# One projection per rotary product instead of two, with products, values and roots in another order

## The chip, the cores and the metric

The kernel runs on one core of one Trainium2 chip. Its time is the device time of one launch in microseconds. Before the change: median 518.13 us of 3 runs (517.62 to 519.33). Engines are named TensorE (PE in the profile, its weight loads PEld), VectorE (DVE), ScalarE (ACT), GpSimd (POOL) and SyncE (SP, which here only issues transfers).

## The reference

One pre-norm transformer layer in float32 on 16 sequences of 256 tokens, width 128: attention with 16 heads of 8 and rotary embedding, then a mixture of experts (one shared, eight routed, top 2, inner width 256).

```python
def apply_rope(x, rope):
    x1 = x[..., ::2]; x2 = x[..., 1::2]
    ang = rope[..., ::2]
    c, s = (jnp.cos(ang), jnp.sin(ang))
    o1 = x1 * c - x2 * s
    o2 = x1 * s + x2 * c
    return jnp.stack((o1, o2), axis=-1).reshape(x.shape)
...
q = (x @ Wq + bq).reshape(B, S, H, Dh).transpose(0, 2, 1, 3)
k = (x @ Wk + bk).reshape(B, S, H, Dh).transpose(0, 2, 1, 3)
v = (x @ Wv + bv).reshape(B, S, H, Dh).transpose(0, 2, 1, 3)
q = apply_rope(q, rope); k = apply_rope(k, rope)
scores = jnp.einsum('bhqd,bhkd->bhqk', q, k) / math.sqrt(Dh)
attn = jax.nn.softmax(scores, axis=-1)
out = jnp.einsum('bhqk,bhkd->bhqd', attn, v)
out = out.transpose(0, 2, 1, 3).reshape(B, S, d)
return out @ Wo + bo
...
x = x + attention(_layernorm(x))
x = x + experts(_layernorm(x))
```

## The kernel before

The program is written engine by engine. Each engine has its own instruction list, in the order in which the code issues it, and semaphores (named ..._ok) join the lists. A wait holds everything behind it on its engine.

The first 330 us are the attention stage: a loop `run(iteration)` over i = -2 to 17 that each engine runs through. In iteration i five stages of five sequences are worked on at once: the front of sequence f = i + 2 (normalised tokens transposed, projected, rotated, split), the row maxima of the scores of sequence i + 1, scores and exponentials of sequence i, the tail (output projection, residual) of i - 1, and second normalisation and gate logits of i - 2. With all five present (i = 2 to 13) the iterations are alike. Afterwards come routing, the shared expert, the expert tiles and the combination of rows; the change doesn't touch these.

The steps that the change and the prediction speak of, in iteration i:

- TensorE: 16 slots. Slot u has `unit(u)`, one 96 x 512 score matmul for the maxima (L1075, into one of two PSUM banks, so it waits until VectorE has reduced unit u - 2), and `head(u)`, two score matmuls (L1093, into one of three banks: it waits for the exponential three heads back). Between them stand `front_tokens` (L1136), `queries` and `keys` (`project`, L1100: for each, one matmul with the weights and one with the weights whose neighbouring columns are swapped), `values` (L1162), four groups of probabilities times values (`heads`, L1044), transposes of the unnormalised output (`rows_0`, `rows_1`, L1106), of the attention (L1195), the output projection (L1205) and the second tokens (L1218). `rows_0` waits for ScalarE's copy of UT, `rows_1` for its copy of the values, the output projection for its copy of the transposed attention.
- VectorE: 16 maxima (`reduce`, L795), and between maxima 3 and 5 the rotary products: `rope_mul` multiplies the projection plus bias by the cosine (L805) and the swapped projection plus its bias by the signed sine (L807). Queries come before maximum 4, keys before maximum 5; rq_ok and rk_ok tell GpSimd. Later in the iteration come the division by the softmax sum, residual, statistics, and the splitting of the maxima.
- GpSimd: two `root` calls (L356 to L361: variance to the power -0.5 and the bias of a normalisation; rs2_ok for sequence i - 2, rs1_ok for sequence i + 3), `rotate` (L406: cosine plus sine part), `low_part` (L411), `add_bias` (L399) and four times `pad_keys` (L417, L420), each of which waits for the transfers that stack its group of heads.
- ScalarE: 16 slots with one exponential each (L513), and between them other steps at fixed slots. It has to run through them in this order:

```python
if slot == 5 and front:
    hi_part()
if slot == 6 and tail:
    evac_heads(i - 1, 1)
if slot == 6 and front and tail:
    values_evac()
if slot == 8 and gates:
    second_apply()
if slot == 9 and more and (i != -2):
    first_apply()
if slot == 11 and tail:
    att_evac()
```

`hi_part` (L523) waits for `rotate`, `second_apply` and `first_apply` (both L481) for rs2_ok and rs1_ok, `att_evac` is L551.
- SyncE: behind the high part and the low part it issues 12 transfers of 64 KB that stack high and low parts into QK for `pad_keys`.

Of the kernel before, what the change touches and what calls it, by code (L numbers as in the profile page):

```python
# [5 lines left out]
ALU = mybir.AluOpType  # L6
# [52 lines left out]
def layer_kernel(nc, x, w_att, b_cols, bo, Wg, w_up, w_down, const, out, xs, ys):  # L59
    with ExitStack() as ctx:  # L60
# [8 lines left out]
        wraw = sb("wraw", [P, 6, D])  # L69
        wg = sb("wg", [P, NE])  # L70
        bcol = sb("bcol", [P, 5])
# [181 lines left out]
        def _(sp):  # L253
# [6 lines left out]
            sp.dma_start(wraw[:, 0:4, :], w_att[:, 0:4 * D].rearrange("p (n d) -> p n d", n=4)).then_inc(wqk_ld, 16)  # L260
            sp.dma_start(bcol[:, :], b_cols).then_inc(bcol_ld, 16)
            load_tokens(1)
            sp.dma_start(wraw[:, 4:6, :], w_att[:, 4 * D:6 * D].rearrange("p (n d) -> p n d", n=2)).then_inc(ld, 16)
# [4 lines left out]
            def iteration(i, ph, has):  # L268
# [5 lines left out]
                if front:  # L274
# [4 lines left out]
                    def stack(g, r):  # L279

                        q, k = ((0, 2), (1, 2), (0, 3))[r]
                        sp.dma_start(QK[32 * r:32 * r + 32, pf, :, g, :].bitcast(F32),
                                     flat[32 * g:32 * g + 32, q:k + 1:k - q, :].bitcast(F32)).then_inc(qk_ok[g], 16)
# [63 lines left out]
        def _(pool):  # L347
# [304 lines left out]
        def _(dve):  # L652
# [23 lines left out]
            dve.tensor_scalar(bv_wide, ones, bcol[:, 4:5], None, ALU.mult).then_inc(bv_ok, 1)  # L676
# [106 lines left out]
            def iteration(i, ph, has):  # L783
# [15 lines left out]
                def rope_mul(n, wait, bank_, done):  # L799
# [229 lines left out]
        def _(pe):  # L1029
# [26 lines left out]
            def iteration(i, ph, has):  # L1056
# [98 lines left out]
                def values():  # L1155
# [5 lines left out]
                    for a in range(TT):  # L1161
                        last = mm(ps[:, PM, a * P:(a + 1) * P], xnT[:, a * P:(a + 1) * P], wraw[:, 4, :],  # L1162
                                  start=True, stop=True)
                    last.then_inc(v_ok, 1)
                    if i == -2:
                        pe.wait_ge(bv_ok, 1)
                        mm(ps[:, SA, 0:D], bv_wide, wraw[:, 5, :], start=True, stop=True).then_inc(bw_ok, 1)
# [30 lines left out]
                def output():  # L1198
# [5 lines left out]
                    for a in range(TT):  # L1204
                        last = mm(ps[:, PM, a * P:(a + 1) * P], attT[:, a * P:(a + 1) * P], wraw[:, 5, :],  # L1205
# [175 lines left out]
def constants():  # L1381
# [6 lines left out]
    for p in range(P):  # L1388
        a = ang[:, (p % DH) // 2]
        c[p, C_ROPE:C_ROPE + S] = np.cos(a)  # L1390
        c[p, C_ROPE + S:C_ROPE + 2 * S] = np.sin(a) if p % 2 else -np.sin(a)
        c[p, C_IDENT + p] = 1.0
        for g in range(G):
            if p < KA:
                c[p, C_MASK + g * J + p % 32 // DH] = 1.0
# [44 lines left out]
```

## Time and profile before

| | |
|---|---|
| median of 3 runs | 518.13 us (517.62 to 519.33) |
| the profiled execution | 517.29 us, its span 515.5 us |
| TensorE busy | 476.6 us, 92% of the span |
| VectorE busy | 374.8 us, 73% |
| GpSimd busy | 346.2 us, 67% |
| ScalarE busy | 300.4 us, 58% |
| chain that ended last | TensorE 35% of the span, VectorE 5% |

Busy times are sums over the span. The timeline rows below give for each engine its instructions in order of time: start, time from first start to last end, engine, line and operation, what it writes and reads with the shape, and the count of like instructions merged into the row. A bracket says how long the engine stood idle before, and which engine and line ended that. One float32 matmul leaves two records, so "x4" at L1100 are two matmuls. Starts can lie before the end of the row ahead, as the next instruction of an engine may begin under the tail of the last.

### The profile page before, as it was taken

How to read it: one execution, taken by the hardware profiler on the slowest of the kernel's cores; microseconds unless marked ns; L12 is line 12 of the kernel's file. 1: busy time of each engine (PE TensorE's matmuls, PEld its weight loads, DVE VectorE, ACT ScalarE, POOL GpSimd, SP SyncE). 2: the span in 40 equal slices, each digit the busy share in tenths (PEclk: the TensorE clock that was granted, in tenths of full speed). 3: DMA queues.
4: the chain of work that ended last, by engine and by line, in shares of the span. 5: the costliest groups of instructions: out<-in, count | busy, mean ns of one | idle time of the engine just before them, and what ended most of it. 6: DMA issues, size and time to landing. Idle time of an engine off the chain costs nothing. (4 is left out here: it accounts for less than half of the span.)

```text
span 515.5 us, 11910 instructions
## 1 busy us (share of the span) xinstructions
PE 476.6 (92%) x3711; PEld 376.1 (73%) x3711; DVE 374.8 (73%) x919; ACT 300.4 (58%) x738; POOL 346.2 (67%) x567
## 2 busy tenths in 40 slices
PE   4589999999999999999999699598999999999994
PEld 3346777777777777777777466357999999999663
DVE  5388688888888788887888888246766568767446
ACT  2115668767776886787687468333555555555310
POOL 4695887688678767777885406777777277067771
PEclk9659999999999999999999899789999999999998
DMA  5442154323223322634232001113444455344532
GB/s 156 100 105 53 41 173 139 91 64 96 58 70 75 94 60 59 208 95 125 65 71 52 18 2 40 40 53 97 132 143 134 123 139 141 91 133 124 153 94 76
DMA packets 55917, 48.73 MB, mean 95 GB/s; under 512 B 7345, under 2 KB 50481, under 8 KB 55857
## 3 DMA queue, kind: packets, MB, share of 16 engines
q1 hardware_dynamic: 51760, 39.58, 28.4%
q0 software_dynamic: 4096, 8.40, 5.6%
q8 instruction: 32, 0.52, 0.5%
q14 instruction: 29, 0.23, 0.1%
HBM read 16.36 MB, written 17.43 MB: 66 GB/s over the span
## 5 line engine op out<-in xcount | busy, mean ns | idle before, releaser
L795 DVE TENSOR_REDUCE MX<-ps 128x2 f32<-128x512 f32 x256 | 169.4, 686 | 48.1 <-PE ps L1075 45.8
L513 ACT ACTIVATE PR<-ps 128x512 f32<-128x512 f32 x256 | 147.6, 601 | 65.1 <-PE ps L1093 63.5
L1075 PE MATMUL ps<-KZ,QK 96*128 96x512 f32 x256 | 119.3, 472 | 12.5 <-DVE MX L795 7.9
L1093 PE MATMUL ps<-QK,KZ 128*128 128x256 f32 x512 | 114.2, 307 | 0.5 <-ACT PR L513 0.4
L1093 PEld LDWEIGHTS ps<-QK,KZ 128*128 128x128 f32 x512 | 91.1, 191 | 29.9 <-issue 18.1
L389 POOL DMA_INDIRECT PR<-ys,SLOT x64 | 63.3, 990 | 42.8 <-DMA ys<-late 23.3
L1337 PE MATMUL ps<-tok,VX 128*128 128x128 f32 x680 | 90.0, 275 | 2.1 <-DVE VX L988 2.0
L420 POOL TENSOR_SCALAR KZ<-QK,cst 128x256 fp32r<-128x256 f32 x192 | 89.4, 488 | 0.0
L1337 PEld LDWEIGHTS ps<-tok,VX 128*128 128x128 f32 x680 | 82.6, 192 | 2.8 <-DVE VX L988 2.8
L373 POOL DMA_INDIRECT xs<-XN,SLOT x64 | 63.1, 986 | 19.5 <-issue 19.5
L1044 PE MATMUL ps<-PR,VX 128*32 128x256 f32 x1024 | 74.2, 385 | 1.3 <-ACT PR L513 0.9
L1075 PEld LDWEIGHTS ps<-KZ,QK 96*128 96x128 f32 x256 | 50.6, 199 | 29.9 <-issue 12.4
L417 POOL TENSOR_TENSOR KZ<-QK,cst 128x256 fp32r<-128x256 f32 x64 | 39.7, 620 | 33.7 <-DMA QK<-HL 33.7
L625 ACT ACTIVATE VX<-ps 128x256 f32<-128x256 f32 x85 | 32.7, 385 | 50.6 <-PE ps L1337 46.0
L988 DVE COPY VX<-up_raw 128x512 f32 x85 | 39.0, 459 | 28.3 <-issue 16.4
L1349 PE MATMUL ps<-dn_raw,VX 128*128 x340 | 51.9, 276 | 0.3 <-DVE VX L978 0.3
L1044 PEld LDWEIGHTS ps<-PR,VX 128*32 128x32 f32 x1024 | 31.3, 109 | 24.1 <-issue 11.1
L1349 PEld LDWEIGHTS ps<-dn_raw,VX 128*128 128x128 f32 x340 | 44.7, 192 | 0.5 <-issue 0.5
L978 DVE TENSOR_TENSOR VX<-VX,ps 128x256 f32<-128x256 f32 x85 | 35.6, 419 | 12.0 <-ACT VX L625 10.3
L1100 PE MATMUL ps<-late,wraw 128*128 128x256 f32 x128 | 35.9, 408 | 2.2 <-ACT late L501 2.2
L406 POOL TENSOR_TENSOR rcs<-rcs 128x512 f32<-128x512 f32 x16 | 20.4, 1272 | 19.3 <-DVE rcs L807 19.3
L1100 PEld LDWEIGHTS ps<-late,wraw 128*128 128x128 f32 x128 | 26.0, 205 | 6.8 <-ACT late L501 2.9
(118 smaller groups left out, 636.6 us busy)
## 6 DMA issues: line engine op xcount, KB each, us to landing
QK<-HL SPq DMA_DIRECT2D x192, 64.0 KB, 2.0
HL<-xs SPq DMA_DIRECT2D x27, 192.0 KB
ys<-late SPq DMA_DIRECT2D x27, 192.0 KB
xs<-XF SPq DMA_DIRECT2D x8, 512.0 KB, 3.5
up_raw<-in_w_up SPq DMA_DIRECT2D x9, 256.0 KB, 2.9
out<-X SPq DMA_DIRECT2D x8, 256.0 KB, 2.9
QK<-QK SPq DMA_DIRECT2D x16, 96.0 KB, 2.2
xs<-XF SPq DMA_DIRECT2D x3, 448.0 KB, 3.9
```

Source lines behind the costliest of these rows:

```text
L373: pool.indirect_dma_start(out=xs[g][:, :], in_=XN2[:, t, :], in_offset=None, out_offset=bass.IndirectOffsetOnAxis(ap=SLOT[:, t, k:k + 1].b ...
L389: pool.indirect_dma_start(out=Y[:, t % NY, k, :], out_offset=None, in_=ys[g][:, :], in_offset=bass.IndirectOffsetOnAxis(ap=SLOT[:, t, k:k ...
L417: pool.tensor_tensor(KZ[:, pf, g, 0, :], QK[:, pf, 1, g, :].bitcast(F32), mask(g, 0).broadcast_to([P, S]), op=ALU.mult)
L420: last = pool.tensor_scalar(KZ[:, pf, g, j, :], QK[:, pf, 1, g, :].bitcast(F32), mask(g, j), 1.0, ALU.mult, ALU.mult)
L513: act.activation(PR[:, h % 8, :, :], ps[:, SB + (pb + h) % 3, :].rearrange("p (a t) -> p a t", a=TT), ACT.Exp, scale=SCALE).then_inc(ex_ok, 1)
L795: dve.tensor_reduce(MX[:, qt, 2 * hp:2 * hp + 2], ps[:, SA + u % 2, :].rearrange("p (h k) -> p h k", h=2), op=ALU.max, axis=AX.X).then_inc ...
L1044: last = mm(ps[32 * j:32 * j + 32, PU, (g % 2) * S:(g % 2 + 1) * S], VX[:, pb, kt, G * g + j, :], PR[:, (G * g + j) % 8, kt, :], start=kt ...
L1075: mm(ps[:, SA + u % 2, :], QK[0:KA, pa, 0, g, qt * P:(qt + 1) * P], KZ[0:KA, pa, g, j:j + 2, :], start=True, stop=True).then_inc(sa_ok, 1)
L1093: last = mm(ps[:, SB + (pb + h) % 3, kt * S:(kt + 1) * S], KZ[:, pb, g, j, kt * P:(kt + 1) * P], QK[:, pb, 0, g, :], start=True, stop=True)
L1100: last = mm(ps[:, PM + bank_, s * S:(s + 1) * S], w, xnT[:, :], start=True, stop=True)
L1337: last = mm(ps[:, UP + i % NUP, q * P:(q + 1) * P], WB[i % 3][:, q * P:(q + 1) * P], XT[:, i % 3, :], start=True, stop=True)
L1349: last = mm(ps[:, TD + i % NTD, 0:D], THID[:, i % 3, v * P:(v + 1) * P], dn_flat[:, bass.ds((e + 1) * (FH * D) + v * D, D)], start=v == 0, ...
```

## The change

The columns of the query and key weights are arranged anew: all first elements of the rotary pairs in partitions 0 to 63, all second ones in 64 to 127, heads of a group interleaved. The swapped projections are then not needed: the sine product reads the other half of the same projection. It becomes two instructions on 64 partitions each, which read from one half and write to the other. The biases, the cosine and sine tables, the masks and the source of the stacking transfers (every fourth partition) follow the new arrangement. The products stand two by two between maxima 3, 4, 5 and 6. The values are projected one slot later. From i = 1 on GpSimd computes the roots after the low part. ScalarE's code is not changed.

```diff
-                                     flat[32 * g:32 * g + 32, q:k + 1:k - q, :].bitcast(F32)).then_inc(qk_ok[g], 16)
+                                     flat[g:P:G, q:k + 1:k - q, :].bitcast(F32)).then_inc(qk_ok[g], 16)
...
-                if gates:
-                    if i >= 3:
-                        pool.wait_ge(xn2_ok, i - 2)
-                    root(i - 2, mv2, rstd2, nbias2, mvs2, rr2, rs2)
-                if -1 <= i < NB - 3:
-                    pool.wait_ge(xn_ok, i + 3)
-                    first_root(i + 3)
+                def roots():
+                    if gates:
+                        if i >= 3:
+                            pool.wait_ge(xn2_ok, i - 2)
+                        root(i - 2, mv2, rstd2, nbias2, mvs2, rr2, rs2)
+                    if -1 <= i < NB - 3:
+                        pool.wait_ge(xn_ok, i + 3)
+                        first_root(i + 3)
+
+                if not front or i < 1:
+                    roots()
...
                     rotate(f)
                     low_part(f)
+                if front and i >= 1:
+                    roots()
                 if front and (i != -2):
                     add_bias(f)
...
-                    dve.scalar_tensor_tensor(rc[:, n, :], ps[:, PM + bank_, 0:S], bcol[:, 2 * n:2 * n + 1],
+                    dve.scalar_tensor_tensor(rc[:, n, :], ps[:, PM + n, 0:S], bcol[:, n:n + 1],
                                              rope[:, 0, :], op0=ALU.add, op1=ALU.mult)
-                    dve.scalar_tensor_tensor(rs[:, n, :], ps[:, PM + bank_, S:2 * S], bcol[:, 2 * n + 1:2 * n + 2],
-                                             rope[:, 1, :], op0=ALU.add, op1=ALU.mult).then_inc(done, 1)
+
+                def rope_sin(n, half):
+
+                    h = P // 2
+                    there, here = slice(half * h, half * h + h), slice(h - half * h, P - half * h)
+                    ins = dve.scalar_tensor_tensor(rs[there, n, :], ps[here, PM + n, 0:S], bcol[here, n:n + 1],
+                                                   rope[here, 1, :], op0=ALU.add, op1=ALU.mult)
+                    if half:
+                        ins.then_inc((rq_ok, rk_ok)[n], 1)
...
                 if front_first:
-                    rope_mul(0, q_ok, 0, rq_ok)
-                    rope_mul(1, k_ok, 1, rk_ok)
+                    for n, ready in enumerate((q_ok, k_ok)):
+                        rope_cos(n, ready); rope_sin(n, 0); rope_sin(n, 1)
...
-                if front and not front_first:
-                    rope_mul(0, q_ok, 0, rq_ok)
+                here = front and not front_first
+                if here:
+                    rope_cos(0, q_ok); rope_sin(0, 0)
                 reduce(4)
-                if front and not front_first:
-                    rope_mul(1, k_ok, 1, rk_ok)
-                reduce(5); reduce(6); reduce(7)
+                if here:
+                    rope_sin(0, 1); rope_cos(1, k_ok)
+                reduce(5)
+                if here:
+                    rope_sin(1, 0); rope_sin(1, 1)
+                reduce(6); reduce(7)
...
                 def project(n, bank_, done):
-                    for s, w in enumerate((wraw[:, 2 * n, :], wraw[:, 2 * n + 1, :])):
-                        last = mm(ps[:, PM + bank_, s * S:(s + 1) * S], w, xnT[:, :], start=True, stop=True)
-                    last.then_inc(done, 1)
+                    mm(ps[:, PM + bank_, 0:S], wraw[:, n, :], xnT[:, :], start=True, stop=True).then_inc(done, 1)
...
                 head(4)
+                unit(5); head(5)
                 if scores:
                     values()
-                unit(5); head(5)
                 unit(6); head(6)
```

VectorE in a steady iteration, from maximum 2 on. L795 and L801 are the maxima, MX their tile, rcs the products (ps the projections, bcol the biases, cst the tables). Before:

```order
L795 TENSOR_REDUCE MX<-ps 128x2 [waits sa_ok] x2
L805 SCALAR_TENSOR_TENSOR rcs<-ps,bcol,cst 128x256 [waits lo_ok,q_ok]
L807 SCALAR_TENSOR_TENSOR rcs<-ps,bcol,cst 128x256
L795 TENSOR_REDUCE MX<-ps 128x2 [waits sa_ok]
L805 SCALAR_TENSOR_TENSOR rcs<-ps,bcol,cst 128x256 [waits k_ok]
L807 SCALAR_TENSOR_TENSOR rcs<-ps,bcol,cst 128x256
L795 TENSOR_REDUCE MX<-ps 128x2 [waits sa_ok] x7
```

And after, at the same place:

```order
L801 TENSOR_REDUCE MX<-ps 128x2 [waits sa_ok] x2
L811 SCALAR_TENSOR_TENSOR rcs<-ps,bcol,cst 128x256 [waits lo_ok,q_ok]
L818 SCALAR_TENSOR_TENSOR rcs<-ps,bcol,cst 64x256
L801 TENSOR_REDUCE MX<-ps 128x2 [waits sa_ok]
L818 SCALAR_TENSOR_TENSOR rcs<-ps,bcol,cst 64x256
L811 SCALAR_TENSOR_TENSOR rcs<-ps,bcol,cst 128x256 [waits k_ok]
L801 TENSOR_REDUCE MX<-ps 128x2 [waits sa_ok]
L818 SCALAR_TENSOR_TENSOR rcs<-ps,bcol,cst 64x256 x2
L801 TENSOR_REDUCE MX<-ps 128x2 [waits sa_ok] x6
```

Four products of 128 partitions have become two of 128 and four of 64, and the last two stand behind one more maximum.

GpSimd in a steady iteration, from the roots on. rstd and nbias are what a root computes, HL the high and low parts, KZ the padded keys. Before:

```order
L356 TENSOR_TENSOR rstd<-mv,epsilon 128x2 [waits mvs2,xn2_ok]
L357 TENSOR_TENSOR nbias<-mv,minus 128x2
L359 TENSOR_TENSOR rstd<-rstd,halves 128x2 [waits rr2]
L361 TENSOR_TENSOR nbias<-nbias,rstd 128x2 [waits rr2]
L356 TENSOR_TENSOR rstd<-mv,epsilon 128x2 [waits mv1,xn_ok]
L357 TENSOR_TENSOR nbias<-mv,minus 128x2
L359 TENSOR_TENSOR rstd<-rstd,halves 128x2 [waits rr1]
L361 TENSOR_TENSOR nbias<-nbias,rstd 128x2 [waits rr1]
L406 TENSOR_TENSOR rcs<-rcs 128x512 [waits rq_ok,rk_ok]
L411 TENSOR_TENSOR HL<-rcs,HL 128x2x256 [waits hi_ok]
L399 TENSOR_TENSOR X<-X,brow 128x256 [waits xn_ok]
L417 TENSOR_TENSOR KZ<-QK,cst 128x256 [waits qk_ok0]
```

And after:

```order
L406 TENSOR_TENSOR rcs<-rcs 128x512 [waits rq_ok,rk_ok]
L411 TENSOR_TENSOR HL<-rcs,HL 128x2x256 [waits hi_ok]
L356 TENSOR_TENSOR rstd<-mv,epsilon 128x2 [waits mvs2,xn2_ok]
L357 TENSOR_TENSOR nbias<-mv,minus 128x2
L359 TENSOR_TENSOR rstd<-rstd,halves 128x2 [waits rr2]
L361 TENSOR_TENSOR nbias<-nbias,rstd 128x2 [waits rr2]
L356 TENSOR_TENSOR rstd<-mv,epsilon 128x2 [waits mv1,xn_ok]
L357 TENSOR_TENSOR nbias<-mv,minus 128x2
L359 TENSOR_TENSOR rstd<-rstd,halves 128x2 [waits rr1]
L361 TENSOR_TENSOR nbias<-nbias,rstd 128x2 [waits rr1]
L399 TENSOR_TENSOR X<-X,brow 128x256 [waits xn_ok]
L417 TENSOR_TENSOR KZ<-QK,cst 128x256 [waits qk_ok0]
```

The eight instructions of the two roots have moved from ahead of the sum of the products to behind the low part.

## Rows read from the trace of the kernel before

**Rows 1.** Busy time by stretch, us: engines with instruction counts, granted clock, DMA share, GB/s.
```profile
108.00:134.00 26.00, 25.85 (x208) 19.77 (x207) 21.17 (x45) 18.76 (x40) 19.29 (x40) 1.00 0.23 57
324.00:328.00 4.00, 2.20 (x25) 1.19 (x14) 0.78 (x2) 1.50 (x4) 3.15 (x5) 1.00 0.11 36
```

**Rows 2.** Timeline of TensorE, one iteration; columns: start us, us, engine, line, operation.
```profile
88.21 0.38 PE L1136 MATMUL ps<-cst,tok 128*128 128x128 f32 x2
...
91.21 1.03 PE L1100 MATMUL ps<-late,wraw 128*128 128x256 f32 x4
91.89 0.59 PE L1093 MATMUL ps<-QK,KZ 128*128 128x256 f32 x2
...
95.28 0.49 PE L1075 MATMUL ps<-KZ,QK 96*128 96x512 f32 x1
...
97.75 0.40 PE L1093 MATMUL ps<-QK,KZ 128*128 128x256 f32 x2
...
102.22 0.64 PE L1205 MATMUL ps<-wraw,late 128*128 128x128 f32 x4
...
106.04 0.38 PE L1136 MATMUL ps<-cst,tok 128*128 128x128 f32 x2
```

**Rows 3.** The view of line L1136: durations in ns, first and last start.
```profile
L1136 PE MATMUL ps<-cst,tok x32: 271/272/447, 6.2 to 266.6; 128*128 128x128 f32 x32
```

**Rows 4.** Timeline of VectorE in the same iteration.
```profile
90.94 1.29 DVE L795 TENSOR_REDUCE MX<-ps 128x2 f32<-128x512 f32 x2 [1.14 <-PE ps L1075]
...
93.67 0.47 DVE L805 SCALAR_TENSOR_TENSOR rcs<-ps,bcol,cst 128x256 f32<-128x256 f32 x1
94.06 0.47 DVE L807 SCALAR_TENSOR_TENSOR rcs<-ps,bcol,cst 128x256 f32<-128x256 f32 x1
94.53 1.97 DVE L795 TENSOR_REDUCE MX<-ps 128x2 f32<-128x512 f32 x3
...
100.37 0.35 DVE L833 RECIPROCAL rden<-ps 128x32 f32<-128x32 f32 x1
100.75 0.42 DVE L837 TENSOR_TENSOR late<-ps,rden 128x256 f32<-128x256 f32 x1
```

**Rows 5.** Timeline of ScalarE in the same iteration.
```profile
95.91 0.63 ACT L523 ACTIVATE HL<-rcs 128x512 fp32r<-128x512 f32 x1 [0.54 <-POOL rcs L406]
...
98.62 0.90 ACT L481 ACTIVATE XN<-X,nbias,rstd 128x128 f32<-128x128 f32 x2
...
99.87 0.90 ACT L481 ACTIVATE tok<-X,nbias,rstd 128x128 f32<-128x128 f32 x2
...
101.70 0.39 ACT L551 ACTIVATE late<-ps 128x256 f32<-128x256 f32 x1
```

**Rows 6.** Timeline of GpSimd in the same iteration.
```profile
90.57 0.21 POOL L356 TENSOR_TENSOR rstd<-mv,epsilon 128x2 f32<-128x2 f32 x1
...
91.79 0.20 POOL L361 TENSOR_TENSOR nbias<-nbias,rstd 128x2 f32<-128x2 f32 x1
...
94.61 1.27 POOL L406 TENSOR_TENSOR rcs<-rcs 128x512 f32<-128x512 f32 x1 [1.28 <-DVE rcs L807]
96.62 1.29 POOL L411 TENSOR_TENSOR HL<-rcs,HL 128x512 fp32r<-128x512 f32 x1 [0.74 <-ACT HL L523]
97.87 0.73 POOL L399 TENSOR_TENSOR X<-X,brow 128x256 f32<-128x256 f32 x1
100.64 0.61 POOL L417 TENSOR_TENSOR KZ<-QK,cst 128x256 fp32r<-128x256 f32 x1 [2.04 <-DMA QK<-HL]
```

**Rows 7.** Timeline of iteration i = 1: TensorE, ScalarE.
```profile
52.15 0.38 PE L1136 MATMUL ps<-cst,tok 128*128 128x128 f32 x2
...
60.88 0.63 ACT L523 ACTIVATE HL<-rcs 128x512 fp32r<-128x512 f32 x1 [1.56 <-POOL rcs L406]
...
62.05 0.50 PE L1093 MATMUL ps<-QK,KZ 128*128 128x256 f32 x2 [0.18 <-ACT PR L513]
```

**Rows 8.** Timeline of VectorE at the start: the first keys' cosine product.
```profile
11.19 0.48 DVE L805 SCALAR_TENSOR_TENSOR rcs<-ps,bcol,cst 128x256 f32<-128x256 f32 x1 [0.83 <-PE ps L1100]
```

More of the change, by code:

```diff
@@ L68, in layer_kernel @@
         cst = sb("cst", [P, C_ALL])
-        wraw = sb("wraw", [P, 6, D])
+        wraw = sb("wraw", [P, 4, D])
         wg = sb("wg", [P, NE])
-        bcol = sb("bcol", [P, 5])
+        bcol = sb("bcol", [P, 3])
         brow = sb("brow", [P, D])
@@ L259, in _ @@
             sp.dma_start(cst[:, :], const).then_inc(cst_ld, 16)
-            sp.dma_start(wraw[:, 0:4, :], w_att[:, 0:4 * D].rearrange("p (n d) -> p n d", n=4)).then_inc(wqk_ld, 16)
+            sp.dma_start(wraw[:, 0:2, :], w_att[:, 0:2 * D].rearrange("p (n d) -> p n d", n=2)).then_inc(wqk_ld, 16)
             sp.dma_start(bcol[:, :], b_cols).then_inc(bcol_ld, 16)
             load_tokens(1)
-            sp.dma_start(wraw[:, 4:6, :], w_att[:, 4 * D:6 * D].rearrange("p (n d) -> p n d", n=2)).then_inc(ld, 16)
+            sp.dma_start(wraw[:, 2:4, :], w_att[:, 2 * D:4 * D].rearrange("p (n d) -> p n d", n=2)).then_inc(ld, 16)
             sp.dma_start(brow[:, :], bo.rearrange("(o d) -> o d", o=1).broadcast_to([P, D])).then_inc(ld, 16)
@@ L675, in _ @@
             dve.wait_ge(bcol_ld, 16)
-            dve.tensor_scalar(bv_wide, ones, bcol[:, 4:5], None, ALU.mult).then_inc(bv_ok, 1)
+            dve.tensor_scalar(bv_wide, ones, bcol[:, 2:3], None, ALU.mult).then_inc(bv_ok, 1)
             steps = [0]
@@ L797, in reduce, with rope_cos @@
                                       op=ALU.max, axis=AX.X).then_inc(mx_ok, 1)
-                def rope_mul(n, wait, bank_, done):
+                def rope_cos(n, wait):
                     f = i + 2
@@ L1161, in values @@
                     for a in range(TT):
-                        last = mm(ps[:, PM, a * P:(a + 1) * P], xnT[:, a * P:(a + 1) * P], wraw[:, 4, :],
+                        last = mm(ps[:, PM, a * P:(a + 1) * P], xnT[:, a * P:(a + 1) * P], wraw[:, 2, :],
                                   start=True, stop=True)
@@ L1166, in values @@
                         pe.wait_ge(bv_ok, 1)
-                        mm(ps[:, SA, 0:D], bv_wide, wraw[:, 5, :], start=True, stop=True).then_inc(bw_ok, 1)
+                        mm(ps[:, SA, 0:D], bv_wide, wraw[:, 3, :], start=True, stop=True).then_inc(bw_ok, 1)
                 def rows_0():
@@ L1204, in output @@
                     for a in range(TT):
-                        last = mm(ps[:, PM, a * P:(a + 1) * P], attT[:, a * P:(a + 1) * P], wraw[:, 5, :],
+                        last = mm(ps[:, PM, a * P:(a + 1) * P], attT[:, a * P:(a + 1) * P], wraw[:, 3, :],
                                   start=True, stop=True)
@@ L1388, in constants @@
     for p in range(P):
-        a = ang[:, (p % DH) // 2]
+        a = ang[:, p // G % (DH // 2)]
         c[p, C_ROPE:C_ROPE + S] = np.cos(a)
-        c[p, C_ROPE + S:C_ROPE + 2 * S] = np.sin(a) if p % 2 else -np.sin(a)
+        c[p, C_ROPE + S:C_ROPE + 2 * S] = np.sin(a) if p < P // 2 else -np.sin(a)
         c[p, C_IDENT + p] = 1.0
@@ L1394, in constants @@
             if p < KA:
-                c[p, C_MASK + g * J + p % 32 // DH] = 1.0
+                c[p, C_MASK + g * J + p % 16 // (DH // 2)] = 1.0
             elif (p - KA) // (2 * J) == g:
@@ L1409, with paired @@
     from concourse.bass_utils import run_bass_kernel_spmd
-    def swapped(a):
+    def paired(a):
         a = np.asarray(a)
-        return a.reshape(a.shape[:-1] + (a.shape[-1] // 2, 2))[..., ::-1].reshape(a.shape)
-    w_att = np.concatenate([np.asarray(L0_attn_Wq), swapped(L0_attn_Wq), np.asarray(L0_attn_Wk),
-                            swapped(L0_attn_Wk), np.asarray(L0_attn_Wv), np.asarray(L0_attn_Wo)], axis=1)
-    b_cols = np.stack([np.asarray(L0_attn_bq), swapped(L0_attn_bq), np.asarray(L0_attn_bk), swapped(L0_attn_bk),
-                       np.asarray(L0_attn_bv)], axis=1)
+        a = a.reshape(a.shape[:-1] + (G, J, DH // 2, 2))
+        return np.moveaxis(a, (-1, -3, -2, -4), (-4, -3, -2, -1)).reshape(a.shape[:-4] + (-1,))
+    w_att = np.concatenate([paired(L0_attn_Wq), paired(L0_attn_Wk), np.asarray(L0_attn_Wv), np.asarray(L0_attn_Wo)], axis=1)
+    b_cols = np.stack([paired(L0_attn_bq), paired(L0_attn_bk), np.asarray(L0_attn_bv)], axis=1)
     w1 = np.concatenate([np.asarray(L0_ffn_Ws1)[None], np.asarray(L0_ffn_We1)])
```

## The prediction

> **What bounds the kernel now.** I read the clock and the busy shares by stretch first, then the rows of TensorE in one iteration, then those of VectorE, ScalarE and GpSimd in the same iteration. In the attention stage TensorE is busy 25.85 of 26 us at a granted clock of 1.00, VectorE 21.17, ScalarE 18.76 [rows 1]. One iteration is one transpose of new tokens (L1136) to the next, 88.21 to 106.04: 17.83 us [rows 2]. The last such transpose stands at 266.6 [rows 3], exactly ten periods later, so the loop is strictly periodic and one iteration stands for the eleven with i = 2 to 12. TensorE hardly ever waits in it. Taken alone that says: take matmuls away and each iteration is shorter. The reader should see in the other engines' rows why I don't forecast that: VectorE, GpSimd and ScalarE form a chain beside TensorE that is late by almost nothing, and the change makes that chain longer by more than it takes from TensorE.
>
> The chain is: products of the rotary embedding (VectorE) -> their sum (GpSimd L406, 94.61 to 95.88) -> high part (ScalarE L523, 95.91) -> low part (GpSimd L411, 96.62) [rows 5, 6]. The high part stands in ScalarE's program between two exponentials, and ScalarE already stood idle 0.54 us for it. From 95.91 to the end of the copy of the transposed attention at 102.09 (L551, 101.70 + 0.39) ScalarE has no idle time at all [rows 5], and the output projection that reads this copy starts at 102.22 [rows 2]. So the slack of the output projection is 0.13 us.
>
> **The change on TensorE and VectorE.** Each iteration loses two of four 128x256 projections. The four-record group L1100 takes 91.21 to 91.89, 0.68 us for two matmuls, and there are two such groups: 0.34 us goes from each, 0.68 us in all [rows 2]. But in this stretch the maxima decide: unit 7 (the score matmul of the eighth maximum, 95.28) waits until the maximum of unit 5 has been taken (94.53 + 0.69 = 95.22) [rows 2, 4]. So what TensorE saves here is only turned into waiting for VectorE, unless VectorE gets there earlier.
>
> VectorE's order before: maxima 2, 3; cos and sin of the queries; maximum 4; cos and sin of the keys; maxima 5, 6, 7. After: maxima 2, 3; cos q, sin q first half; maximum 4; sin q second half, cos k; maximum 5; both halves of sin k; maxima 6, 7. A product costs 0.39 us to the next start (93.67 to 94.06), and lasts 0.47 to 0.48; a maximum costs 0.60 (two in 1.29 with the last lasting 0.69) [rows 4]. A half-product handles 64 partitions but the same 256 elements in each, so I take it at the price of a whole one. Ahead of maximum 5 there are four products as before. What is new is that the keys are complete only after maximum 5 and two more products. With tails overlapped as in the rows: 90.94 + 1.20 + 0.80 + 0.60 + 0.80 = 94.34 for maximum 5, then 0.60 + 0.40 + 0.47 = 95.81 for the last product's end, where before it was 94.06 + 0.47 = 94.53. That is 1.28 us later.
>
> The unknown is the handover. In all the rows a product starts 0.08 us before its predecessor ends; every one of those instructions reads and writes from the same first partition. The halves read from partition 64 and write from 0, or the reverse. Where an instruction must wait for its predecessor's end, as the multiply behind the reciprocal does (100.37 + 0.35 = 100.72, start 100.75), it starts 0.03 us after it [rows 4]. The difference is 0.11 us. Six handovers before the last product's end change halves (sin q first half, maximum 4, sin q second half, cos k, and the two halves of sin k): 0.66 us. I take them as paid, since no row shows an overlap between different partitions: the products are then 1.94 us late. The lower end is 1.28, and 0.5 if a half-product took 0.2 us instead of 0.4; the upper end is 2.6, if a handover costs twice as much.
>
> The page "VectorE: DVE Perf Modes" of the Trainium skill, section "Two Vector instructions with no wait between them", says that an instruction whose inputs or output start in another group of 32 partitions than the last ones in that memory is held until all earlier ones have finished. By that rule the six handovers are paid; no row of this trace has such a pair, so the trace neither confirms nor denies it. Without the rule the sum would be that of the first rival below.
>
> **Moved: GpSimd's roots.** Two roots (four instructions each) stood in the time in which GpSimd waited for the products: from 90.57 to 94.61 - 1.28 = 93.33, and then it was idle another 1.28 us [rows 6]. So they cost nothing. Now they start when the low part ends. The first (rs2, for the second normalisation, L481 to XN at 98.62) takes 1.42 us (90.57 to 91.99), both take 2.76 us. With the products 1.94 late the sum starts at 96.55, the high part at 97.85, the roots at 97.87 + 1.94 = 99.81, ready at 101.23 and 102.57. ScalarE would reach the second normalisation at 98.62 + 1.94 = 100.56 and now waits until 101.27: 0.71 us. The first normalisation (L481 to tok) follows 1.25 us behind, 102.52, and waits for 102.57, start 102.61. From there to the copy L551 it is 101.70 - 99.87 = 1.83 us, and 0.39 us for the copy: 104.83 [rows 5]. The output projection starts at 104.87 in place of 102.22.
>
> That is +2.65 us per iteration, and nothing gives it back: TensorE's program is in order, behind the output projection it is full as before, and the next round of products starts from TensorE's matmuls again. The 0.68 us that it saves are in this already, as waiting. The period becomes 20.5 us. Queued behind the moved roots are the bias add and the padded keys; these waited 2.04 us for their transfer anyway (100.64) [rows 6]. The roots fill that wait, the padded keys come about 2.7 us later, as much as the whole iteration is longer, so they stay early. The stacking transfers now read every fourth partition; number and size are the same, and they have the same cover. Values projected later: they need the first product pair complete (94.36), would block unit 5 where they stood, and now block unit 6, which has time until maximum 5 is done. I count 0.
>
> **A natural test of the chain.** In iteration i = 1 GpSimd was late by itself: the high part started 60.88 - 52.15 = 8.73 us into the iteration, against 95.91 - 88.21 = 7.70 in the steady one: 1.03 us late. Head 9's score matmul started 9.90 us in (with a recorded wait for ScalarE), against 9.54: 0.36 us late [rows 2, 5, 7]. That is what a queue with some 0.7 us of slack at that head gives; so lateness of the high part does reach TensorE.
>
> **The sum.** Eleven iterations at 2.65 make 29.2 us. Iteration 13 has no first normalisation: it pays the lateness and the first root but less behind it, about 1.4. Iterations 0 and 1 have fewer tasks on ScalarE; about 1 each. At the start VectorE waits for TensorE's projections (0.83 us before the product at 11.19) [rows 8], there the missing matmuls help: about -0.6 by the same rows. Sum +32 us. The profiled execution took 517.3 us, so 549.3; against the median of 518.1: 550.
>
> **Rivals.**
> 1. Tails overlap across halves: products 1.28 late. Output projection +2.65 - 0.66 = +2.0 per iteration: 11 x 2.0 + 1 = 23, so 541 us. For it: every row overlaps. Against: none of them changes partitions. The same time comes out if the handovers are paid but ScalarE doesn't feel the roots (11 x 1.9 + 2).
> 2. Half the partitions take half the time: products 0.5 late, output +1.2: 531 us. Against it: nothing in the trace; what speaks against it is only that the elements in each partition are unchanged.
> 3. Faster, the other side: ScalarE's queue swallows the lateness. TensorE then gains what VectorE gives at unit 7, 95.28 against 94.34 + 0.69 + 0.05 = 95.08: 0.2 us x 14, and about 1 at the start: 514 us. The point from which it decides is at the high part: up to about 0.4 us late, the heads' exponentials arrive in time. Natural test and the 0.13 us of slack at the output projection speak against it.
> 4. Longer: each handover costs twice as much or the strided transfers land later than the roots hide: above 557. The clock isn't a case: with TensorE busy only 2.20 of 4 us it was still granted 1.00 [rows 1].
>
> **Chances.** Forecast (544 to 556) 0.50; rival 1 (536 to 544) 0.25; rival 2 (525 to 536) 0.08; longer 0.07; faster 0.07, no difference 0.03. A measurement of this kernel tells apart about 0.3%, 1.6 us. The range leaves out the faster cases, the longer ones and part of rival 2: 530 to 557; faster 0.07, same 0.03, slower 0.90.
>
> **What would show it.** The steps: transpose to transpose of new tokens 20.5 us (19.9 for rival 1, 17.6 for rival 3); half-products at 0.47 us, starting behind, not before, their predecessor's end; the high part 9.6 us into the iteration with a ScalarE idle of over 2 us ahead of it, released by GpSimd's L406; ScalarE idle about 0.7 us before the second normalisation, released by GpSimd's root; TensorE waiting for ScalarE at heads 9 and 10 and at the output projection, and its busy share in the stage near 88%; GpSimd no longer waiting 2 us for the stacked keys. If the high part isn't later by more than 0.4 us, or ScalarE has its idle time elsewhere than there, the forecast is wrong in its base.

## The result: 550.6 us, 6.1% slower

The changed kernel takes 550.61 us (median of 4 runs, 549.02 to 551.17), the kernel before, run beside it, 518.73 (4 runs, 517.62 to 519.51). The ratio is 1.061, with an interval of 1.058 to 1.064. The profiled execution took 550.53 us, its span 548.7 against 515.5, so the trace has 33.2 us to account for.

Busy times of the whole span (first row), and the groups of the page's fifth part for the engines on the chain (columns as before: busy, mean ns, then idle time ahead and its releaser):

```profile
PE 482.1 (88%) x3647; PEld 366.2 (67%) x3647; DVE 397.5 (72%) x951; ACT 300.7 (55%) x738; POOL 345.1 (63%) x567
...
L406 POOL TENSOR_TENSOR rcs<-rcs 128x512 f32<-128x512 f32 x16 | 20.4, 1272 | 80.6 <-DVE rcs L818 80.6
...
L529 ACT ACTIVATE HL<-rcs 128x512 fp32r<-128x512 f32 x16 | 10.1, 631 | 57.4 <-POOL rcs L406 52.6
L818 DVE SCALAR_TENSOR_TENSOR rcs<-ps,bcol,cst 64x256 f32<-64x256 f32 x64 | 30.9, 483 | 1.4
```

A product on 64 partitions takes 483 ns, as much as one on 128: the half costs a whole. GpSimd's sum and ScalarE's high part now stand behind idle time of 80.6 and 57.4 us, each naming the engine ahead of it on the chain (GpSimd's is that long also because the roots no longer stand in it).

Where the 33.2 us are, by the starts of the transposes of new tokens (L1151, before L1136):

| part | before | after | difference | forecast |
|---|---|---|---|---|
| start, up to the first | 35.18 | 35.35 | +0.2 | -0.6 |
| iteration 0 | 16.97 | 19.62 | +2.65 | about +1 |
| iteration 1 | 18.21 | 19.14 | +0.9 | about +1 |
| iterations 2 to 12 | 11 x 17.83 | 11 x 20.43 | +28.6 | +29.2 |
| iteration 13 and all behind | 249.0 | 249.8 | +0.8 | +1.4 |

The first two rows swing from run to run with TensorE's granted clock; the section on the forecast comes back to this. The loop is again strictly periodic. Busy time by stretch, answering [rows 1]: three microseconds of iteration 0, and one steady iteration.

```profile
41.00:42.00 1.00, 0.25 (x2) 0.25 (x3) 0.94 (x3) 0.56 (x2) 0.00 (x0) 1.00 0.00 0
...
44.00:45.00 1.00, 0.31 (x2) 0.31 (x2) 1.00 (x2) 0.00 (x0) 1.00 (x1) 1.00 0.00 0
...
47.00:48.00 1.00, 1.00 (x5) 0.83 (x4) 0.38 (x1) 1.00 (x3) 0.86 (x2) 0.50 0.37 126
...
115.03:135.46 20.43, 18.36 (x149) 12.83 (x148) 16.39 (x35) 13.55 (x30) 13.39 (x28) 1.00 0.21 64
```

In the steady iteration TensorE is busy 18.36 of 20.43 us, 90%, at a full clock; in iteration 0 it was granted 0.50 for a while, behind stretches with little work. Its timeline in this iteration, answering [rows 2]:

```profile
115.03 0.38 PE L1151 MATMUL ps<-cst,tok 128*128 128x128 f32 x2
...
121.22 0.71 PE L1177 MATMUL ps<-wraw,late 128*128 128x128 f32 x4 [0.98 <-DVE rcs L818]
...
122.33 0.50 PE L1092 MATMUL ps<-KZ,QK 96*128 96x512 f32 x1
...
125.85 0.50 PE L1110 MATMUL ps<-QK,KZ 128*128 128x256 f32 x2 [0.68 <-ACT PR L519]
...
131.62 0.71 PE L1220 MATMUL ps<-wraw,late 128*128 128x128 f32 x4 [0.25 <-ACT late L557]
...
135.46 0.38 PE L1151 MATMUL ps<-cst,tok 128*128 128x128 f32 x2
```

The values (L1177) wait for a product, head 9 (125.85) for an exponential, the output projection (131.62) for ScalarE's copy: long waits where TensorE had hardly any. VectorE, answering [rows 4]:

```profile
117.77 1.29 DVE L801 TENSOR_REDUCE MX<-ps 128x2 f32<-128x512 f32 x2 [1.15 <-PE ps L1092]
118.98 0.47 DVE L811 SCALAR_TENSOR_TENSOR rcs<-ps,bcol,cst 128x256 f32<-128x256 f32 x1
119.47 0.49 DVE L818 SCALAR_TENSOR_TENSOR rcs<-ps,bcol,cst 64x256 f32<-64x256 f32 x1
119.97 0.69 DVE L801 TENSOR_REDUCE MX<-ps 128x2 f32<-128x512 f32 x1
120.69 0.48 DVE L818 SCALAR_TENSOR_TENSOR rcs<-ps,bcol,cst 64x256 f32<-64x256 f32 x1
121.20 0.48 DVE L811 SCALAR_TENSOR_TENSOR rcs<-ps,bcol,cst 128x256 f32<-128x256 f32 x1
121.60 0.68 DVE L801 TENSOR_REDUCE MX<-ps 128x2 f32<-128x512 f32 x1
122.31 0.98 DVE L818 SCALAR_TENSOR_TENSOR rcs<-ps,bcol,cst 64x256 f32<-64x256 f32 x2
```

Add each duration to its start. Behind 118.98 + 0.47 = 119.45 the half-product starts at 119.47; behind 119.96 the maximum at 119.97; behind 120.66 the next half at 120.69. Only the queries' cosine product (118.98, ahead of 117.77 + 1.29 = 119.06) and maximum 5 (121.60, ahead of 121.68), which keep their predecessor's partitions, start ahead of its end, as the products and maxima did before. ScalarE and GpSimd, answering [rows 5, 6]:

```profile
124.68 0.63 ACT L529 ACTIVATE HL<-rcs 128x512 fp32r<-128x512 f32 x1 [3.78 <-POOL rcs L406]
...
128.05 0.88 ACT L487 ACTIVATE XN<-X,nbias,rstd 128x128 f32<-128x128 f32 x2 [0.52 <-POOL nbias L361]
...
129.45 0.88 ACT L487 ACTIVATE tok<-X,nbias,rstd 128x128 f32<-128x128 f32 x2
...
131.20 0.37 ACT L557 ACTIVATE late<-ps 128x256 f32<-128x256 f32 x1
```

```profile
123.38 1.27 POOL L406 TENSOR_TENSOR rcs<-rcs 128x512 f32<-128x512 f32 x1 [5.98 <-DVE rcs L818]
...
127.82 0.20 POOL L361 TENSOR_TENSOR nbias<-nbias,rstd 128x2 f32<-128x2 f32 x1
...
129.16 0.20 POOL L361 TENSOR_TENSOR nbias<-nbias,rstd 128x2 f32<-128x2 f32 x1
...
130.00 0.62 POOL L417 TENSOR_TENSOR KZ<-QK,cst 128x256 fp32r<-128x256 f32 x1
```

The roots stand behind the low part; each normalisation starts when its root is ready (127.82 + 0.20, 129.16 + 0.20); the padded keys (130.00) no longer wait for their transfer.

### The profile page after: what moved, and what is told of

Its sections match the earlier page's. It is cut to its first block and busy times, and to the rows that moved or that the text cites. A ratio compares the mean times of both kernels' runs of the same rounds, so it can differ in the third digit from the quotient of the medians.

```text
span 548.7 us, 11814 instructions
## 1 busy us (share of the span) xinstructions
PE 482.1 (88%) x3647; PEld 366.2 (67%) x3647; DVE 397.5 (72%) x951; ACT 300.7 (55%) x738; POOL 345.1 (63%) x567
## 5 line engine op out<-in xcount | busy, mean ns | idle before, releaser
L801 DVE TENSOR_REDUCE MX<-ps 128x2 f32<-128x512 f32 x256 | 170.0, 687 | 55.8 <-PE ps L1092 52.1
L519 ACT ACTIVATE PR<-ps 128x512 f32<-128x512 f32 x256 | 144.4, 596 | 47.5 <-PE ps L1110 46.0
L1092 PE MATMUL ps<-KZ,QK 96*128 96x512 f32 x256 | 120.7, 478 | 12.2 <-DVE MX L801 8.5
L1110 PE MATMUL ps<-QK,KZ 128*128 128x256 f32 x512 | 118.0, 315 | 11.7 <-ACT PR L519 11.7
L1110 PEld LDWEIGHTS ps<-QK,KZ 128*128 128x128 f32 x512 | 88.2, 191 | 49.3 <-ACT PR L519 24.1
L406 POOL TENSOR_TENSOR rcs<-rcs 128x512 f32<-128x512 f32 x16 | 20.4, 1272 | 80.6 <-DVE rcs L818 80.6
L529 ACT ACTIVATE HL<-rcs 128x512 fp32r<-128x512 f32 x16 | 10.1, 631 | 57.4 <-POOL rcs L406 52.6
L818 DVE SCALAR_TENSOR_TENSOR rcs<-ps,bcol,cst 64x256 f32<-64x256 f32 x64 | 30.9, 483 | 1.4
```

The source lines that it names most:

```text
L519: act.activation(PR[:, h % 8, :, :], ps[:, SB + (pb + h) % 3, :].rearrange("p (a t) -> p a t", a=TT), ACT.Exp, scale=SCALE).then_inc(ex_ok, 1)
L801: dve.tensor_reduce(MX[:, qt, 2 * hp:2 * hp + 2], ps[:, SA + u % 2, :].rearrange("p (h k) -> p h k", h=2), op=ALU.max, axis=AX.X).then_inc ...
L1092: mm(ps[:, SA + u % 2, :], QK[0:KA, pa, 0, g, qt * P:(qt + 1) * P], KZ[0:KA, pa, g, j:j + 2, :], start=True, stop=True).then_inc(sa_ok, 1)
L1110: last = mm(ps[:, SB + (pb + h) % 3, kt * S:(kt + 1) * S], KZ[:, pb, g, j, kt * P:(kt + 1) * P], QK[:, pb, 0, g, :], start=True, stop=True)
```

## Experiments

Each ratio is to runs of the kernel before taken beside it (medians 518.0 us, 519.1 and 518.8); "period" is transpose to transpose in the steady iterations.

**1. The saving by itself** (kernel before; the swap of the pairs is left out):

```
-   for s, w in enumerate((wraw[:, 2*n, :], wraw[:, 2*n + 1, :])):
-       last = mm(ps[:, PM + bank_, s*S:(s+1)*S], w, xnT[:, :], ...)
+   mm(ps[:, PM + bank_, 0:S], wraw[:, 2*n, :], xnT[:, :], ...)      # sine product reads 0:S too
```

> The kernel before with one projection matmul each for queries and keys instead of two; the sine product reads the same projection, so the swap of the pairs is left out. Instruction counts, order and roots as before. My theory: VectorE's maxima and products set unit 7 (it starts behind maximum 5), so the 0.68 us that TensorE saves per iteration turn into waiting; the period falls by at most 0.1 us, plus about 1 us at the start: 516 to 518.5 us. Rival (TensorE's work is the bound of an iteration): 0.68 x 13, about -9, so 509 to 510 us.

512.63 us, ratio 0.988 (0.984 to 0.991). Period 17.62, 0.21 less; the start is 2.1 us shorter, 33.05. That is between the two expectations. TensorE's row of unit 7:

```profile
128.20 0.51 PE L1075 MATMUL ps<-KZ,QK 96*128 96x512 f32 x1 [0.32 <-DVE MX L795]
```

It still waits for the maximum of unit 5, as argued: 0.68 us less work gave 0.21. That it gave 0.21 and not under 0.1 fits two small waits of VectorE for TensorE in the kernel before, 0.12 us ahead of the queries' product and 0.09 ahead of maximum 5. The prediction had not counted them. Even the 0.21 is not had everywhere: 3 of the 11 steady iterations in the trace (i = 2, 7, 12) take 18.1 to 18.3 us, and the mean of the eleven is 17.77, only 0.06 less than before. In these three GpSimd's sum starts with no idle time ahead of it, right behind the roots:

```profile
163.40 1.27 POOL L406 TENSOR_TENSOR rcs<-rcs 128x512 f32<-128x512 f32 x1
```

and the high part in this iteration (i = 7) starts 8.10 us in, where it is 7.57 in i = 3. So this change can gain at most 0.21 us an iteration and 2 at the start, if all else stays, and GpSimd is the next engine in the way.

**2. The roots**: back at their old place in the changed kernel, and moved alone in the kernel before.

```
 # roots ahead, in the kernel after              # roots alone, in the kernel before
-    if not front or i < 1:                      -    <the two roots, ahead of the sum>
-        roots()                                 +    if not front or i < 1: roots()
+    roots()                                          ... low_part(f)
     ... low_part(f)                             +    if front and i >= 1: roots()
-    if front and i >= 1: roots()
```

> The changed kernel with GpSimd's roots back ahead of the sum of the products. My theory: ScalarE's idle time of 0.52 us ahead of the second normalisation goes and the output projection comes 0.5 us earlier, eleven times: about -5.5, 545 us; the period falls from 20.42 to 19.9. Rival (the moved roots cost nothing, since ScalarE and TensorE wait for other things there): 550 us, as the changed kernel. GpSimd then waits about 2 us for the stacked keys again, at no cost.

> The kernel before with only GpSimd's roots moved behind the low part. By the prediction's step: high part on time, roots ready 0.7 and 0.8 us after ScalarE wants them, no slack behind: the output projection 0.7 to 0.8 us late, period 18.6 in place of 17.83, 526 us. By the changed kernel's idle column (0.52 us ahead of the second normalisation) alone: 524. Rival (the moved roots only hurt because the products are late too): 518.

Roots ahead: 541.74, ratio 1.045 (1.041 to 1.049), period 19.64: 0.79 less, 8.9 us in all, where 545 was expected. ScalarE's rows:

```profile
142.11 0.63 ACT L526 ACTIVATE HL<-rcs 128x512 fp32r<-128x512 f32 x1 [3.79 <-POOL rcs L406]
...
144.82 0.90 ACT L484 ACTIVATE XN<-X,nbias,rstd 128x128 f32<-128x128 f32 x2
...
146.07 0.90 ACT L484 ACTIVATE tok<-X,nbias,rstd 128x128 f32<-128x128 f32 x2
```

High part to XN 2.71 us, XN to tok 1.25; with the roots behind it was 3.37 and 1.40. The difference, 0.81, is what the roots cost; the idle column showed only 0.52. My expectation had taken the column; the prediction had taken starts and came to 0.80 (0.71 + 0.09). Roots alone: 524.91, ratio 1.012 (1.008 to 1.015), period 18.50, 0.67 more, near the 0.7 to 0.8 expected. So the roots cost something even where the products are on time.

**3. The handovers**: each half-product of the sine made on all 128 partitions, reading and writing the same ones, as many instructions as in the changed kernel. One of each pair writes to a spare tile, and the swap of the pairs is left out.

```
-   there, here = slice(half * h, half * h + h), slice(h - half * h, P - half * h)
+   there = here = slice(0, P)
```

> The changed kernel with each half-product of the sine made on all 128 partitions, read from the partitions it writes to (one of each pair goes to a spare tile), so the same number of instructions with the same elements per partition, but none changes partitions. The swap of the pairs is left out. My theory: the six handovers cost 0.11 us each, the last product ends 0.66 us earlier, the period falls from 20.42 to about 19.8: -7, 543 us. Rival 1 (the cost is the number of products, the change of partitions costs nothing): 550. Rival 2 (half the partitions are cheaper than all): slower than the changed kernel.

539.15, ratio 1.040 (1.037 to 1.043), period 19.75: 0.68 less. VectorE:

```profile
115.06 0.48 DVE L812 SCALAR_TENSOR_TENSOR rcs<-ps,bcol,cst 128x256 f32<-128x256 f32 x1
115.45 0.48 DVE L819 SCALAR_TENSOR_TENSOR spare<-ps,bcol,cst 128x256 f32<-128x256 f32 x1
115.84 0.68 DVE L802 TENSOR_REDUCE MX<-ps 128x2 f32<-128x512 f32 x1
116.43 0.48 DVE L819 SCALAR_TENSOR_TENSOR rcs<-ps,bcol,cst 128x256 f32<-128x256 f32 x1
```

Twice the partitions, the same 0.48 us, and the overlap of 0.08 to 0.09 us is back: 0.39 from start to start in place of 0.49 to 0.51. The six handovers are worth 0.68 a period (forecast 0.66). The edit changes the number of partitions together with where they start, so it doesn't tell these two apart. The median fell further than expected, by 11.5 us: 7.6 in the steady iterations (11 x 0.68, less rounding), 1.1 at the start, most of the rest in iterations 0 and 1.

**4. The order of the key products**: all ahead of maximum 5; then the same with two idle 128x256 matmuls in each of TensorE's two waits.

```
     rope_sin(0, 1); rope_cos(1, k_ok)           unit(5); head(5)
+    rope_sin(1, 0); rope_sin(1, 1)          +   fill(6, 2)       # 2 matmuls, result unread
 reduce(5)                                       values()
-    rope_sin(1, 0); rope_sin(1, 1)              unit(6); head(6)
                                             +   fill(7, 2)
                                                 unit(7); heads(3); head(7)
```

> The changed kernel with the last two half-products (keys) ahead of maximum 5 rather than behind it. The products then end about 0.6 us earlier and maximum 5, and with it unit 7 on TensorE, about 1.1 us later. My theory (the chain sum, high part, ScalarE sets the output projection; unit 7 has slack in it now): the period falls by about 0.6, -6 to -7: 544 us. Rival (unit 7 on TensorE sets the period): +1.1 x 12, about 563 us.

> The variant with the keys' half-products ahead of maximum 5, and two idle matmuls of 128x256 in each of TensorE's two waits (ahead of the values and ahead of unit 7), written to a score bank that is overwritten next. My theory: its median of 551 in place of 544 comes from iterations at a granted clock of 0.85 (22.1 us in place of 19.8); with the waits filled the clock stays at 1.00 and all iterations take 19.8 us: 544 us, with more work on TensorE. Rival (these iterations are long for another reason): 551 or, with the added 1.4 us of matmuls, more.

Unfilled: 550.89, ratio 1.061 (1.057 to 1.065), as slow as the changed kernel, though its normal iterations are 19.8 us, just as expected. By stretch (us, PE, PEld, DVE, ACT, POOL, clock, DMA share, GB/s):

```profile
94.78:117.04 22.26, 20.23 (x149) 14.77 (x147) 16.87 (x38) 13.74 (x30) 14.77 (x31) 0.85 0.29 98
117.04:136.83 19.79, 17.51 (x148) 12.69 (x147) 16.61 (x37) 13.53 (x30) 11.00 (x23) 1.00 0.19 57
100.00:101.00 1.00, 0.02 (x1) 0.02 (x1) 0.94 (x3) 0.65 (x2) 0.00 (x0) 1.00 0.00 0
102.00:103.00 1.00, 0.16 (x2) 0.00 (x0) 0.97 (x2) 0.00 (x0) 0.48 (x1) 1.00 0.00 0
104.00:105.00 1.00, 1.00 (x13) 0.53 (x16) 0.69 (x1) 0.93 (x2) 0.48 (x1) 0.50 0.00 0
```

and TensorE's timeline there:

```profile
100.98 0.71 PE L1175 MATMUL ps<-wraw,late 128*128 128x128 f32 x4 [0.98 <-DVE rcs L818]
...
103.21 0.79 PE L1090 MATMUL ps<-KZ,QK 96*128 96x512 f32 x1 [1.05 <-DVE MX L801]
```

After the waits of 0.98 and 1.05 us the granted clock falls to 0.50, its level of 1.2 GHz, and the score matmul that follows takes 0.79 us instead of 0.50. Of the eleven steady iterations three are hit in full (22.1 to 22.3 us, clock 0.85) and two in part (20.7 us, 0.92), and iteration 1 as well (20.31 us, 0.92). Filled: 543.04 us (542.72 to 543.3), ratio 1.047 (1.044 to 1.050):

```profile
112.21:132.02 19.81, 19.25 (x157) 13.99 (x156) 16.52 (x35) 13.54 (x30) 13.11 (x27) 1.00 0.18 56
```

The same 19.8 us at a clock of 1.00 in all eleven, and iteration 1 takes 18.76. So 7 to 8 us of the unfilled run were the clock, and TensorE's short waits set it off. This theory held; the expectation for the unfilled run missed it. Why some iterations of the same shape are hit and others not stays open.

**5. The layout alone**: the changed kernel with the old order of products, and values and roots at their old places (edits of 2 and 6 together, and `rope_cos; rope_sin; rope_sin` ahead of maxima 4 and 5).

> The changed kernel with the products in the old order (each three together, ahead of maxima 4 and 5), the values and the roots in their old places: what the new arrangement of the weights does alone. My theory: six products and six handovers all ahead of maximum 5: unit 7 1.7 us late, products 1.7 us late, TensorE waits 2.3 us ahead of unit 7; period 19.5, about +22: 540 us, plus 2 us per iteration in which the clock falls, as in the variant with the keys ahead of maximum 5. Rival (the order of the changed kernel is what makes it slow): below 530.

542.41 (538.59 to 547.05, 6 runs) is the middle of two groups: three runs took 538.6 to 539.2 us at a mean granted clock of 0.97, three 545.6 to 547.1 us at 0.95 to 0.96. The ratio, 1.039 (1.035 to 1.043), leaves out the longest and so stands for 539.2. In the trace, of a run of the longer group, undisturbed iterations are shorter than expected (19.09 for 19.5), and four of the eleven are hit by the clock:

```profile
93.49:112.58 19.09, 17.19 (x149) 12.75 (x147) 15.97 (x35) 13.57 (x30) 14.37 (x30) 1.00 0.38 130
112.58:134.72 22.14, 20.23 (x148) 14.76 (x147) 16.08 (x36) 13.87 (x30) 15.98 (x33) 0.85 0.24 75
```

Undisturbed, one projection with four half-products costs 19.08 - 17.83 = 1.25 us an iteration in the old order. The order two by two, with the values one slot later, adds 0.56 (19.64 of roots ahead). But none of that kernel's eleven iterations falls to the lower clock, so its 541.7 us lies between the two groups.

**6. The values**: back ahead of unit 5 in the changed kernel.

```
+    if scores: values()
     unit(5); head(5)
-    if scores: values()
```

> The changed kernel with the values projected ahead of unit 5, as in the kernel before. They wait for the queries' last half-product, 0.7 us after unit 5 could start; unit 5 and with it maximum 5 come 0.4 to 0.5 us later, the last products too. My theory: period 20.9 in place of 20.42, +5: 555 us. So the move of the values is a gain of its own. Rival (nothing, as I counted in the sum): 550.6.

558.47, ratio 1.077 (1.074 to 1.079), period 21.03. TensorE, then VectorE:

```profile
122.58 0.71 PE L1177 MATMUL ps<-wraw,late 128*128 128x128 f32 x4 [1.44 <-DVE rcs L818]
```

```profile
123.59 0.69 DVE L801 TENSOR_REDUCE MX<-ps 128x2 f32<-128x512 f32 x1 [0.55 <-PE ps L1092]
```

The values wait 1.44 us with unit 5 behind them, and maximum 5 then waits for unit 5. The move in the change is worth 0.60 us an iteration: without it the change would have cost 40 us.

**7. Can the chain start earlier?** Three attempts to have the keys' projection ready sooner, so that their products stand ahead of maxima 2 and 3. In 7a (kernel before) it goes behind the maxima's transpose, in 7b (kernel before) ahead of it, in 7c the same in roots ahead. In 7b and 7c the values stand behind unit 5, in 7a ahead of it.

```
-   unit(1); head(1); maxima_rows(); heads(2)
+   unit(1); head(1); maxima_rows(); keys(); heads(2)      # 7a
+   unit(1); head(1); keys(); maxima_rows(); heads(2)      # 7b, 7c
...
+   if here: <key products>                                # ahead of reduce(2)
    reduce(2); reduce(3)
```

> The kernel before with the keys projected right behind the maxima's transpose and their products made ahead of maxima 2 and 3, in the time in which VectorE waits for TensorE (1.14 us). Four products and four matmuls as before. My theory: maximum 5 no longer holds unit 7, the products end about 0.9 us earlier; TensorE then never waits, period 17.6: -2.5 to -3, 515 us. Rival (the two products delay maxima 2 and 3 and so units 4 and 5 by as much): 518 or more.

> The kernel before with the keys projected between head 1 and the maxima's transpose, so that the latter still shares its time with the group of heads; their two products stand ahead of maxima 2 and 3, the values one slot later. My theory: in the variant with the keys behind the maxima's transpose the 0.9 us lost per iteration come from there (that transpose, the keys and the group of heads one after the other take 2.61 us; 1.41 + 0.68 were expected) and from the values' wait. With both mended the period is 17.6: about -3, 515 to 516 us. Rival (the two products ahead of maxima 2 and 3 cost it): 525 or more.

> The changed kernel with the roots back, the keys projected between head 1 and the maxima's transpose, and their three products ahead of maxima 2 and 3, where VectorE waits for TensorE. The queries' products stand around maximum 4. My theory: the products end 0.2 us later than in the kernel before and maximum 5 0.2 us later; period 18.0, start 1 us shorter: 519 to 521 us, nearly all of the 32 us back. Rival (six products with six handovers are too much wherever they stand): 535 or more.

| | us | ratio | period |
|---|---|---|---|
| 7a | 529.44 | 1.020 (1.017 to 1.023) | 18.73 |
| 7b | 521.95 | 1.006 (1.004 to 1.008) | 18.12 |
| 7c | 527.50 | 1.016 (1.014 to 1.019) | 18.59 |

All three expectations failed. TensorE of 7a:

```profile
130.26 1.13 PE L1100 MATMUL ps<-late,wraw 128*128 128x256 f32 x4
131.32 1.07 PE L1044 MATMUL ps<-PR,VX 128*32 128x256 f32 x16
```

and of 7b:

```profile
126.85 0.40 PE L1093 MATMUL ps<-QK,KZ 128*128 128x256 f32 x2
127.25 1.13 PE L1100 MATMUL ps<-late,wraw 128*128 128x256 f32 x4
128.31 0.30 PE L1120 MATMUL ps<-cst,MHL 128*32 128x128 f32 x1
```

The keys' group takes 1.06 us to the next start in both (130.26 to 131.32, 127.25 to 128.31), against 0.68 between score and head matmuls [rows 2]. With TensorE full, a move there has a price of its own, 0.38 us. What makes it isn't shown. In both, a matmul with 32 columns of weights follows; but the group's first weight load is also not hidden (PEld idle for 0.20 us ahead of it in 7a, for 0.21 in 7b, where it waits for ScalarE's copy of the tokens). 7c is 23 us below the changed kernel, 9 of them by the roots and 14 by the keys, so the lateness of the products is indeed a large part of the loss. But its values wait for the last half-product of the queries and hold unit 6, head 6 and unit 7:

```profile
135.63 0.71 PE L1175 MATMUL ps<-wraw,late 128*128 128x128 f32 x4 [1.37 <-DVE rcs L815]
```

Nothing tried beats the kernel before except the saving alone, which has no swap in it.

## Why the forecast held, step by step

| step | forecast | measured |
|---|---|---|
| price of a half-product | a whole one's, 0.47 to 0.48 us | 0.483 |
| a changed half costs a handover | 0.11 each, 0.66 in all | 0.68 (whole sines) |
| the sum on GpSimd late by | 1.94 | 8.35 - 6.40 = 1.95 |
| high part, into the iteration | 9.6 | 124.68 - 115.03 = 9.65 |
| wait of the second normalisation | 0.71 | 0.66 by starts (0.52 in the idle column) |
| output projection, later by | 2.65 | 16.59 - 14.01 = 2.58 |
| period | 20.5 | 20.43 |
| TensorE's share | near 88% | 90% |

- **What bounds it.** The rows and runs agree that a chain of the three other engines sets the period. The saving alone gave at most 0.21 us an iteration, whole sines 0.68, roots ahead 0.79. The 2.60 split into 1.25 for the layout in the old order, 0.56 for the new order with the values' new place, and 0.79 for the roots, by the periods 17.83, 19.08, 19.64 and 20.43. Of the slack of 0.13 us at the output projection nothing is left, it waits 0.25. Head 9 waits for ScalarE too, as foretold; head 10 shows no wait.
- **The handover.** This was the open term; rival 1 (541 us) hung on it. The trace of the change shows each instruction with other starting partitions 0.01 to 0.03 us behind its predecessor's end, and whole sines removes both the rows and the time. A seventh, ahead of maximum 6 (start 123.33, behind 122.31 + 0.98 = 123.29), lies behind the last product, and the prediction didn't count it. The trace agrees with the Trainium skill's page "VectorE: DVE Perf Modes", section "Two Vector instructions with no wait between them", by which such an instruction is held until all earlier ones have finished. Rival 2 (halves at half price) falls with the 483 ns, rival 3 with a high part that is 1.95 us late.
- **The roots.** Right in place and size. The stacking transfers take 2.2 us from issue to landing in place of 2.0, but the padded keys don't wait for them behind the roots (130.00), so this half of rival 4 falls too.
- **The values.** The 0 held for the new place, where the wait of 0.98 us costs nothing: maximum 5 starts with no idle time ahead of it. What the move is worth the prediction left open: against the old place it is 0.60 us an iteration (experiment 6).
- **The clock: this step failed.** The prediction ruled it out by one row (2.20 of 4 us busy at 1.00 [rows 1]). But in the kernel before itself the granted clock is 0.50 from 16 to 39 us, 0.57 over iteration -1 and 0.88 over iteration 0. In the changed kernel it falls in iteration 0: with TensorE busy only 0.25 us of 41 to 42 and 0.31 of 44 to 45, it was granted 0.50 at 47. The steady iterations kept 1.00, so the forecast didn't suffer much by it.
- **Iteration 0**, +2.65 for about +1. Up to the end of iteration 0, roots alone has the code of the kernel before and roots ahead that of the changed kernel, so their traces are second executions of the same work:

| | first transpose | iteration 0 | clock in iteration 0 |
|---|---|---|---|
| kernel before | 35.18 | 16.97 | 0.88 |
| roots alone | 36.02 | 18.06 | 0.83 |
| changed kernel | 35.35 | 19.62 | 0.91 |
| roots ahead | 35.48 | 18.95 | 1.00 |

  The same code differs by 1.1 us in one pair and 0.7 in the other, so the difference lies anywhere from 0.9 to 2.65 us. That "about +1" was mis-sized isn't shown.
- **The start**, +0.2 for -0.6. The first sum comes 0.44 us earlier (11.70 for 12.14), as argued, the second 0.17 later (18.28 for 18.11). But in roots alone, with the code of the kernel before, the second sum starts at 18.95: its projections took 3.50 us in place of 2.72, at a clock that fell earlier (0.50 over 15 to 16 us, where the kernel before had 0.76). So the sign is open. What the handovers take here is shown: whole sines has its first transpose at 34.25, 1.1 us ahead of the changed kernel.
- **Iteration 13: mis-sized**, +0.8 for +1.4. No run took it apart; it stays open. The misses against the sum, +1.65 and +0.8, -0.6 and -0.6 (11 x 0.05 in the steady iterations), add up to 1.2 us: the profiled execution took 550.5 for 549.3. That they are of both signs is luck, and the first two depend on how the clock fell in these two executions; the steady iterations alone hold to 0.6.

## What to carry to other kernels

Work that is taken from the busiest engine is worth only what the next chain beside it leaves free: read how late each hand-over between the other engines may come (here 0.13 us) before pricing the saving. In a case like this one, count a product on fewer partitions as a whole one if its elements per partition stay (0.48 us for both), and add a serial handover for each change of starting partitions (0.11 us here). If a change makes TensorE wait in several places close together, look at the granted clock by the microsecond; a period can be right in undisturbed iterations while others lose 2 us. And before a part of the kernel that runs in part at the lower clock is compared, look at a second execution of the same code: here it differed by up to 1.1 us in one iteration.

## What I had not expected of the hardware

- Two waits of TensorE of only about 1 us each, with a burst between them (100.98 to about 102.2), were followed by 1.2 GHz from a point between 103 and 104 to about 109, in full in 3 of the 11 steady iterations, in part in 2, and not in the others of the same shape. Four extra matmuls in those waits kept 1.00 and took 7 to 8 us off the kernel.
- A wait that interrupts ScalarE costs about 0.14 us more than its idle column says, since the overlap with the predecessor's end is lost too (0.66 by starts, 0.52 in the column).
- Two matmuls of 128x256 (four records) took 1.06 us to the next start where they stood beside a group with 32 columns of weights, 0.68 between groups with 128.
- With 0.68 us less work on TensorE the iterations didn't stay alike: every fifth (i = 2, 7, 12) took 0.5 to 0.7 us longer than the 17.62 of the others, with GpSimd behind.
